# Five weight splits, a one-hot and a context remainder on GpSimd, and second-layer keys and final values as rounded products, in a two-layer cross-attention kernel

## The chip, the cores and the metric

The kernel runs on one core of one Trainium2 chip. The metric is the device time of one execution in microseconds (us). Of the kernel before, three runs are shown.

## The reference, cut to what matters

There are 16 sequences of 512 tokens by 256 channels, each with a context of 64 rows by 256 channels. Layer 0 attends with 16 heads to the three context rows around each token's index; layer 1 is a softmax attention over all 64 context rows, followed by a layer norm.

```python
# layer 0
q = split(rmsnorm(x_tokens, gamma_q) @ Wq.T); kn = rmsnorm(ctx, gamma_kv)
k = split(kn @ Wk.T); v = split(kn @ Wv.T)
mask = abs(ctx_pos - ctx_index_per_token) <= 1
w = square(relu(q @ k.T / sqrt(hd))); w = where(mask, w, 0)
x = x_tokens + ((w / max(w.sum(-1), EPS_DEN)) @ v) @ Wo.T
# layer 1
q = gelu(x @ Wq + bq); k = gelu(ctx @ Wk + bk); v = gelu(ctx @ Wv + bv)
x = (softmax(q @ k.T) @ v) @ Wf + bf + x
out = (x - mean) * rsqrt(var + LN_EPS) * ln_gamma + ln_beta
```

The kernel applies Wf to the values of the context rows ahead of the attention (the "final values", v @ Wf + bf), and the softmax weights to those.

## The kernel before

Each engine has its own stream of instructions, written out by hand in the order of execution; semaphores tie the streams together. No planner orders anything.

**Head.** Once for all sequences, the 16 x 64 context rows are projected: eight tiles of layer-0 keys and values (`keys_values0(t)`), second-layer keys `k1T` in four blocks (`keys1(n, e)`: half n of the context, half e of the channels), second-layer values `v1T` in four blocks (`values1(n, e)`), and the final values in four pairs of tiles (`final_values(pair)`). ScalarE (ACT) scales and rounds the keys and values of layer 0 (`round_keys_values`), VectorE (DVE) makes their remainders (`keys_values_remainder`), and the results cross partitions by DMA.

**Steps.** Then a software pipeline runs over s = 1 to 16, in which five sequences are in work: e (load and split of x), a (layer-0 queries, picking keys), f (weights and picking values), b (output projection, layer-1 queries and scores), n (softmax, output, layer norm). The step with f = 0 (s = 2) and the step with f = 1 (s = 3) also hold the last of the head's work: second-layer values and keys, and the final values.

**Rounded products.** A float32 matrix product is done in one of two ways. Either plain (`mm` on float32 operands, which the profile shows as two matrix instructions for each call), or by `product` (L530): both operands are split into a rounded part (type float32r) and a remainder, and three float32r matmuls are added: high x high, low x high, high x low. Before the change, `keys1` (L513) and `final_values` (L560) are plain; queries, projections, `values1` and most of `keys_values0` are rounded products.

**Splits.** A split is two instructions: a rounding copy, then a subtraction. On VectorE before the change: the one-hot of sequence 0 (L1285, L1315), the remainder of the second half of the context (L1325), the Wv split (L1334 to L1336), and in the step f = 0 the splits of Wo and Wq of layer 1 (L1393 to L1400). GpSimd (POOL) makes the remainders of x (`split_x_lo`, L387), the later one-hots (L421), the sum of two attention parts (`pair_sum`, L429), the zeroing of the shifted key buffers (`clear_shifted`, L365), the context scales (`context_scale`, L376), and the layer norm's gamma and beta.

**Waits around the change.** TensorE (PE) waits for the second context remainder at L640, for the Wv split at L690, for both layer-1 weights at L716, and for `att_ready` (L729) before the second half of the queries of sequence 1. VectorE's `attend(f, 0)` and `attend(f, 1)` (L1305) release `att_ready`; GpSimd's `pair_sum` waits for the second of them. The sync queue (SP) moves the final values to their place in `final_rows` (L289), over a buffer in which the raw weights lie, and loads x for the third sequence behind it.

Of the kernel before, what the change touches and what calls it, by code (L numbers as in the profile page):

```python
# [7 lines left out]
P = 128  # L8
# [16 lines left out]
def xattn_pair(nc: bass.Bass, xT, x, ctx, ctxT, idx, vectors, wq0T, wk0T, wv0T, wo0T,  # L25
# [9 lines left out]
    with es:  # L35
# [34 lines left out]
        wf_raw = sb("wf_raw", [P, DC, D])  # L70

# [43 lines left out]
        ct_lo = (o_lo, xp_lo)  # L115
        v1T = bufs[:, 1:3, :]
# [43 lines left out]
        twice_ready = sem("twice_ready")  # L160
        pair_ready, last_pair = sem("pair_ready"), sem("last_pair")
# [30 lines left out]
        def f32_view(t):  # L192
            return t.bitcast(f32)
# [55 lines left out]
        def _(sp):  # L249
# [39 lines left out]
            def final_rows(group):  # L289

                sp.wait_ge(vf_copied, 2 * group + 2)
                for half in range(2):
                    for odd in range(2):
                        sp.dma_start(vfd[half * K:(half + 1) * K, 8 * group + odd:8 * group + 8:2, :],
                                     vfn[odd * K:(odd + 1) * K, 4 * group:4 * group + 4, :]).then_inc(vfd_in, 16)
# [65 lines left out]
        def _(pool):  # L361
# [28 lines left out]

            context_scale(0)
            pool.wait_ge(wkv_ready, 2)
            split_x_lo(0)
            context_scale(1)
            split_x_lo(1)
# [24 lines left out]

            def build_onehot(a):  # L421

                pool.wait_ge(idx_in, 16 * a + 16)
                pool.wait_ge(cst_in, 16)
                if a > 1:
                    pool.wait_ge(vg_mm, 3 * (a - 1))
                G.tensor_scalar(onehot[:, a % 2, :], idx_ring[:, a % RING, :], pos, None, ALU.is_equal).then_inc(onehot_ready, 1)  # L427
# [27 lines left out]
            def step(e, a, f, b, n):  # L455
                if a is not None and f is not None:
                    build_onehot(a)
                if n is not None:
                    norm_factors(n)
                    scale_gamma(n)  # L460
                if f is not None:
                    pair_sum(f)
                if e is not None and e > 1:
                    split_x_lo(e)
                if n is not None:
                    scale_beta(n)
                    write_rows(n)
# [41 lines left out]
        def _(pe):  # L509
# [10 lines left out]

            def context_sums():

                pe.wait_ge(ctx_sq_ready, 1)
                pe.wait_ge(ones_set, 1)
                for t in range(4):
                    for c in range(DC):
                        last = mm(ps[:, SUMS_BANK, t:t + 1], ctx_sq[:, c, t * P:(t + 1) * P], ones[:, 0:1], start=(c == 0), stop=(c == DC - 1))
                last.then_inc(cms_mm, 1)
# [31 lines left out]
            def final_values(pair):  # L560

                for t in (2 * pair, 2 * pair + 1):
                    for c in range(DC):
                        last = mm(ps[:, VF_BANKS[pair], (t % 2) * D:(t % 2 + 1) * D], v1T[:, c, t * P:(t + 1) * P], wf_raw[:, c, :],  # L564
                                  start=(c == 0), stop=(c == DC - 1))
                last.then_inc(vf_mm, 1)
# [73 lines left out]
            pe.wait_ge(ct_lo_ready, 2)  # L640
# [11 lines left out]
            keys1(0, 1)  # L652
            pe.wait_ge(ctxT_in[1], 16)
            keys1(1, 0)

            def step(e, a, f, b, n):
# [3 lines left out]
                if f == 1:  # L660
                    pe.wait_ge(vf_copied, 1)
                    final_values(2)
# [26 lines left out]
                if f == 0:  # L689
# [4 lines left out]
                    keys1(1, 1)  # L694
# [16 lines left out]
                if b is not None:  # L711
# [3 lines left out]
                    if b == 0:  # L715
                        pe.wait_ge(w1_ready, 2)  # L716
# [35 lines left out]
                if b is not None:  # L752
                    queries1(0)
# [7 lines left out]
                if f == 0:  # L761
                    pe.wait_ge(wf1_in, 16 * 2)
                    final_values(0)
# [482 lines left out]
        def _(dve):  # L1246
# [38 lines left out]
            def build_onehot(a):  # L1285

                dve.wait_ge(idx_in, 16 * a + 16)
                V.tensor_scalar(onehot[:, a % 2, :], idx_ring[:, a % RING, :], pos, None, ALU.is_equal).then_inc(onehot_ready, 1)
# [25 lines left out]
            dve.wait_ge(cst_in, 16)  # L1314
            build_onehot(0)  # L1315
# [9 lines left out]
            context_remainder(1)  # L1325
# [7 lines left out]
            dve.wait_ge(wv1_in, 16)  # L1333
            V.tensor_copy(v1_hi[:, :, :], raw["v1"]).then_inc(v1_hi_ready, 1)  # L1334
            dve.wait_ge(v1_hi_ready, 1)
            V.tensor_tensor(v1_lo[:, :, :], raw["v1"], f32_view(v1_hi[:, :, :]), ALU.subtract).then_inc(v1_ready, 1)  # L1336

            def step(e, a, f, b, n):
# [32 lines left out]
                if n is not None:  # L1371
# [3 lines left out]
                    i.then_inc(stats_ready, 1)  # L1375
                if f is not None:
# [16 lines left out]
                if f == 0:  # L1393
                    dve.wait_ge(w1_in, 16 * 2)
                    for t in range(2, 6):
                        dve.wait_ge(kv_in[t], 32)
                    for i, name in enumerate(("o0", "q1")):
                        V.tensor_copy(w_hi[name][:, :, :], raw[name]).then_inc(w1_hi_ready, 1)
                        dve.wait_ge(w1_hi_ready, i + 1)
                        V.tensor_tensor(w_lo[name][:, :, :], raw[name], f32_view(w_hi[name][:, :, :]), ALU.subtract).then_inc(w1_ready, 1)  # L1400
# [253 lines left out]
```

## Time and profile before

| | |
|---|---|
| median of three runs | 340.69 us (340.58 to 340.76) |
| profiled execution | 340.69 us, span of the core 338.9 us |
| PE, PEld | 324.2 us (96% of the span), 238.9 us (70%) |
| DVE | 287.2 us (85%) |
| ACT | 250.3 us (74%) |
| POOL | 231.9 us (68%) |
| HBM | read 25.14 MB, written 8.39 MB |

How to read it: the span is what the core's records cover; the execution's time has some 1.8 us around it. A busy share is an average over stages; PE is matmul, PEld the load of weights beside it. DVE is VectorE, ACT ScalarE, POOL GpSimd, SP the sync engine, whose queue only issues transfers. L12 is line 12 of the kernel before. Matmul durations overlap each other, so the time that one costs is read from the distance between starts, or from the chain of waits, which lists the time each piece takes up.

### The profile page before, as it was taken

The page shows a single profiled execution, that of the slowest core. Times are in us where ns is not written, and L with a number is a line of the kernel's source. Part 1 is how long each engine was busy: PE and PEld are TensorE (multiplying, and loading weights), DVE is VectorE, ACT ScalarE, POOL GpSimd, SP SyncE. Part 2 cuts the span into 40 slices and gives each one's busy share as a digit, 9 for nine tenths or more (in the row PEclk, how much of TensorE's full clock was granted, in tenths as well). Part 3 has the DMA queues.
Part 4 walks back from the last instruction along what each step waited for, and adds up shares of the span by engine and source line. Part 5 has one row for each costly group of instructions (what it writes and reads, how often), then busy time and mean ns, then how long its engine had stood idle before and what let it go on. Part 6 is the DMA issues. An engine that isn't in the chain of part 4 may idle for free.

```text
span 338.9 us, 5711 instructions
## 1 busy us (share of the span) xinstructions
PE 324.2 (96%) x1914; PEld 238.9 (70%) x1914; DVE 287.2 (85%) x456; ACT 250.3 (74%) x598; POOL 231.9 (68%) x233
## 2 busy tenths in 40 slices
PE   8999999999999999999999999999999999999980
PEld 3675778868686878676768687777778686867750
DVE  2789598888888888898989989898888888889766
ACT  4798523587878796969696969697888878785752
POOL 4416170246979696979888797979797979765414
PEclk9999999999999999999999999999999999999996
DMA  7986735934343433426161717162525343110103
GB/s 233 390 263 192 199 113 125 253 90 132 86 181 98 162 118 132 148 95 185 65 215 62 218 62 214 67 202 78 190 88 166 100 147 100 50 62 0 64 0 124
DMA packets 30268, 46.34 MB, mean 137 GB/s; under 512 B 2400, under 2 KB 16736, under 8 KB 30240
## 3 DMA queue, kind: packets, MB, share of 16 engines
q1 hardware_dynamic: 27264, 37.86, 36.9%
q0 software_dynamic: 2016, 7.34, 5.3%
q10 hardware_dynamic: 960, 0.79, 0.7%
q8 instruction: 15, 0.25, 0.3%
q14 instruction: 13, 0.11, 0.1%
HBM read 25.14 MB, written 8.39 MB: 99 GB/s over the span
## 4 chain that ended last, share of the span: by engine, by line
PE 79%; DVE 11%; ACT 5%; DMA 2%; issue 2%; ACTq 0%; DVEq 0%
PE ps L532 12%; PE ps L533 12%; PE ps L534 12%; PE ps L583 7%; PE ps L610 6%; PE ps L577 6%; PE ps L782 4%; PE ps L668 4%; PE ps L703 4%; PE ps L749 4%; DMA vfd<-wv0T 2%; PE ps L564 2%; PE ps L673 1%; PE ps L792 1%; DVE kv L1261 1%
## 5 line engine op out<-in xcount | busy, mean ns | idle before, releaser
L1297 DVE TENSOR_TENSOR qkp<-ps,bufs 128x1024 f32<-128x1024 f32 x48 | 56.0, 1218 | 9.5 <-ACT bufs L1039 8.1
L443 POOL TENSOR_TENSOR bufs<-bufs,lng_twice 128x1024 f32<-128x1024 f32 x14 | 33.7, 2409 | 26.7 <-ACT bufs L1078 24.6
L432 POOL TENSOR_TENSOR qkp<-qkp 128x1024 f32<-128x1024 f32 x15 | 36.0, 2398 | 21.6 <-DVE qkp L1308 21.6
L389 POOL TENSOR_TENSOR x_lo<-x_ring,x_hi 128x1024 fp32r<-128x1024 f32 x16 | 38.2, 2388 | 8.1 <-ACT x_hi L1035 8.1
L1116 ACT ACTIVATE xp_hi<-bufs 128x512 fp32r<-128x512 f32 x28 | 17.7, 632 | 31.9 <-DVE bufs L1385 31.9
L1308 DVE TENSOR_TENSOR qkp<-ps,wn 128x1024 f32<-128x1024 f32 x31 | 37.6, 1214 | 3.8 <-PE ps L583 3.8
L448 POOL TENSOR_TENSOR bufs<-bufs,lnb_row 128x1024 f32<-128x1024 f32 x14 | 33.5, 2396 | 0.1
L1039 ACT ACTIVATE bufs<-ps 128x512 f32<-128x512 f32 x32 | 19.2, 602 | 14.3 <-PE ps L534 14.3
L532 PE MATMUL ps<-x_hi,wh_q 128*128 128x512 f32 x64 | 26.6, 416 | 0.1
L1046 ACT ACTIVATE bufs<-bufs 128x256 f32<-128x256 f32 x64 | 25.6, 407 | 0.0
L1078 ACT ACTIVATE bufs<-ps,nbias,half_rstd 128x256 f32<-128x256 f32 x52 | 25.2, 566 | 0.4
L533 PE MATMUL ps<-x_hi,wl_q 128*128 128x512 f32 x64 | 25.2, 393 | 0.0
L534 PE MATMUL ps<-x_lo,wh_q 128*128 128x512 f32 x64 | 25.0, 390 | 0.0
L427 POOL TENSOR_SCALAR onehot<-idx_ring,cst 128x512 fp32r<-128x512 int32 x15 | 24.0, 1600 | 0.6
L532 PE MATMUL ps<-xp_hi,wh_q 128*128 128x512 f32 x60 | 23.8, 397 | 0.1
L610 PE MATMUL ps<-qkp,cst 128*32 128x384 f32 x256 | 24.0, 492 | 0.0
L534 PE MATMUL ps<-xp_lo,wh_q 128*128 128x512 f32 x60 | 23.5, 391 | 0.0
L532 PE MATMUL ps<-o_hi,wh_o 128*128 128x512 f32 x60 | 23.5, 391 | 0.0
L533 PE MATMUL ps<-xp_hi,wl_q 128*128 128x512 f32 x60 | 23.4, 390 | 0.0
L533 PE MATMUL ps<-o_hi,wl_o 128*128 128x512 f32 x60 | 23.4, 389 | 0.0
L534 PE MATMUL ps<-o_lo,wh_o 128*128 128x512 f32 x60 | 23.4, 389 | 0.0
L1385 DVE TENSOR_TENSOR bufs<-ps,x_ring 128x512 f32<-128x512 f32 x28 | 19.2, 686 | 3.5 <-PE ps L534 3.5
(257 smaller groups left out, 921.0 us busy)
## 6 DMA issues: line engine op xcount, KB each, us to landing
x_ring<-xT SPq DMA_DIRECT2D x16, 512.0 KB, 3.5
bufs<-x SPq DMA_DIRECT2D x16, 512.0 KB, 5.0
out<-bufs POOLq DMA_DIRECT2D x14, 512.0 KB, 3.3
idx_ring<-idx SPq DMA_DIRECT2D x16, 256.0 KB, 3.8
wkv_lo<-kv SPq DMA_DIRECT2D x32, 126.0 KB
kvs<-kv SPq DMA_DIRECT2D x30, 126.0 KB
vfd<-bufs SPq DMA_DIRECT2D x8, 256.0 KB, 4.7
qkp<-ctxT SPq DMA_DIRECT2D x2, 512.0 KB, 6.6
```

The costliest lines, as they stand in the source:

```text
L389: G.tensor_tensor(x_lo[:, :, :], x_ring[:, e % RING, :, :], f32_view(x_hi[:, :, :]), ALU.subtract).then_inc(xl_ready, 2)
L432: G.tensor_tensor(att[:, 1, :, :], att[:, 0, :, :], att[:, 1, :, :], ALU.add).then_inc(pair_ready, 1)
L443: G.tensor_tensor(zo, zn, lng_twice[:, :].unsqueeze(1).broadcast_to([P, TT, D]), ALU.mult).then_inc(zg_ready, 1)
L448: G.tensor_tensor(zo, zo, lnb_row[:, :].unsqueeze(1).broadcast_to([P, TT, D]), ALU.add).then_inc(zo_ready, 1)
L532: mm(o, hi, m_hi, start=start, stop=False)
L533: mm(o, lo, m_hi, start=False, stop=False)
L534: last = mm(o, hi, m_lo, start=False, stop=stop)
L610: i = mm(ps[32 * j:32 * j + 32, 0, 0:SHIFTS * P].rearrange("p (s t) -> p s t", s=SHIFTS), sum_sel[:, g, :], qk[:, :, g, j * P:(j + 1) * P] ...
L1046: A(x_rows[:, j, :], x_rows[:, j, :], ACT.Square, scale=FLOOR_SCALE, accum_out=floor[:, a % 2, j:j + 1]).then_inc(floor_ready, 1)
L1078: i = A(zn[:, j, :], out_rows(j), ACT.Identity, bias=nbias[:, j:j + 1], scale=half_rstd[:, j:j + 1])
L1297: V.tensor_tensor(qk[:, s, :, :], ps[:, bank0:bank0 + 2, :], q0, ALU.mult).then_inc(qk_ready, 1)
L1308: V.tensor_tensor(dst.rearrange("p a (h d) -> p (a h) d", d=HD), picked(bank0).rearrange("p a (h d) -> p (a h) d", d=HD), wn[:, s, :, :].r ...
```

## The change

The diff, cut to its core (declarations of semaphores are left out):

```diff
...
         wf_raw = sb("wf_raw", [P, DC, D])
+        wk1_hi = sb("wk1_hi", [P, DC, D], f32r)
+        wk1_lo = sb("wk1_lo", [P, DC, D], f32r)
...
         ct_lo = (o_lo, xp_lo)
+        v1T_hi, v1T_lo = (o_hi, xp_hi), (o_lo, xp_lo)
+        wf_hi, wf_lo = wk1_hi, wk1_lo
         v1T = bufs[:, 1:3, :]
...
         twice_ready = sem("twice_ready")
         pair_ready, last_pair = sem("pair_ready"), sem("last_pair")
...
                 sp.wait_ge(vf_copied, 2 * group + 2)
+                if group == 1:
+                    sp.wait_ge(w1_ready, 2)
                 for half in range(2):
...
+            def build_onehot(a):
+                pool.wait_ge(idx_in, 16 * a + 16)
+                pool.wait_ge(cst_in, 16)
+                if a > 1:
+                    pool.wait_ge(vg_mm, 3 * (a - 1))
+                G.tensor_scalar(onehot[:, a % 2, :], idx_ring[:, a % RING, :], pos, None, ALU.is_equal).then_inc(onehot_ready, 1)
+            def context_remainder():
+                pool.wait_ge(ct_hi_ready, 2)
+                G.tensor_tensor(ct_lo[1][:, :, :], ctxT_sb[:, :, 512:1024], f32_view(ct_hi[1][:, :, :]), ALU.subtract).then_inc(ct_lo_second, 1)
+            def split_wk1():
+                pool.wait_ge(wk1_in, 16)
+                G.tensor_scalar(wk1_hi[:, :, :], raw["k1"], 1.0, None, ALU.mult).then_inc(wk1_hi_ready, 1)
+                pool.wait_ge(wk1_hi_ready, 1)
+                G.tensor_tensor(wk1_lo[:, :, :], raw["k1"], f32_view(wk1_hi[:, :, :]), ALU.subtract).then_inc(wk1_ready, 1)
+            def split_wf():
+                pool.wait_ge(wf1_in, 16 * 2)
+                pool.wait_ge(k1_mm, 4)
+                G.tensor_scalar(wf_hi[:, :, :], wf_raw[:, :, :], 1.0, None, ALU.mult).then_inc(wf_hi_ready, 1)
+                pool.wait_ge(wf_hi_ready, 1)
+                G.tensor_tensor(wf_lo[:, :, :], wf_raw[:, :, :], f32_view(wf_hi[:, :, :]), ALU.subtract).then_inc(wf_ready, 1)
+            def split_w1(i, name):
+                pool.wait_ge(w1_in, 16 * 2)
+                for t in (2 + 2 * i, 3 + 2 * i):
+                    pool.wait_ge(kv_in[t], 32)
+                G.tensor_scalar(w_hi[name][:, :, :], raw[name], 1.0, None, ALU.mult).then_inc(w1_hi_ready, 1)
+                pool.wait_ge(w1_hi_ready, i + 1)
+                G.tensor_tensor(w_lo[name][:, :, :], raw[name], f32_view(w_hi[name][:, :, :]), ALU.subtract).then_inc(w1_ready, 1)
+            def split_second_values(c):
+                pool.wait_ge(v1_copied, 2 * DC)
+                G.tensor_scalar(v1T_hi[1][:, c, :], v1T[:, c, 512:1024], 1.0, None, ALU.mult).then_inc(second_hi, 1)
+                pool.wait_ge(second_hi, c + 1)
+                G.tensor_tensor(v1T_lo[1][:, c, :], v1T[:, c, 512:1024], f32_view(v1T_hi[1][:, c, :]), ALU.subtract).then_inc(second_split, 1)
+            def split_v1():
+                pool.wait_ge(wv1_in, 16)
+                G.tensor_scalar(v1_hi[:, :, :], raw["v1"], 1.0, None, ALU.mult).then_inc(v1_hi_ready, 1)
+                pool.wait_ge(v1_hi_ready, 1)
+                G.tensor_tensor(v1_lo[:, :, :], raw["v1"], f32_view(v1_hi[:, :, :]), ALU.subtract).then_inc(v1_ready, 1)
             context_scale(0)
...
             split_x_lo(0)
+            pool.wait_ge(wq0_ready, 1)
+            build_onehot(0)
+            context_remainder()
+            split_wk1()
             context_scale(1)
+            split_v1()
             split_x_lo(1)
...
-            def build_onehot(a):
-                pool.wait_ge(idx_in, 16 * a + 16)
-                pool.wait_ge(cst_in, 16)
-                if a > 1:
-                    pool.wait_ge(vg_mm, 3 * (a - 1))
-                G.tensor_scalar(onehot[:, a % 2, :], idx_ring[:, a % RING, :], pos, None, ALU.is_equal).then_inc(onehot_ready, 1)
             def pair_sum(f):
...
                     scale_gamma(n)
+                if f == 0:
+                    split_w1(0, "o0")
+                    split_wf()
                 if f is not None:
                     pair_sum(f)
+                if f == 0:
+                    split_second_values(0)
+                    split_second_values(1)
                 if e is not None and e > 1:
                     split_x_lo(e)
+                if f == 0:
+                    split_w1(1, "q1")
                 if n is not None:
...
+            def split_keys1(n, e):
+                i = 2 * n + e
+                for c in range(DC):
+                    cols = slice(e * P, (e + 1) * P)
+                    product(ps[:, K1_BANKS[i], :], wk1_hi[:, c, cols], wk1_lo[:, c, cols], ct_hi[n][:, c, :], ct_lo[n][:, c, :],
+                            c == 0, c == DC - 1, k1_mm)
             def context_sums():
...
+                n = pair // 2
                 for t in (2 * pair, 2 * pair + 1):
+                    tokens = slice((t % 4) * P, (t % 4 + 1) * P)
                     for c in range(DC):
-                        last = mm(ps[:, VF_BANKS[pair], (t % 2) * D:(t % 2 + 1) * D], v1T[:, c, t * P:(t + 1) * P], wf_raw[:, c, :],
-                                  start=(c == 0), stop=(c == DC - 1))
+                        last = product(ps[:, VF_BANKS[pair], (t % 2) * D:(t % 2 + 1) * D], v1T_hi[n][:, c, tokens], v1T_lo[n][:, c, tokens],
+                                       wf_hi[:, c, :], wf_lo[:, c, :], c == 0, c == DC - 1)
                 last.then_inc(vf_mm, 1)
...
             pe.wait_ge(ct_hi_ready, 2)
-            pe.wait_ge(ct_lo_ready, 2)
+            pe.wait_ge(ct_lo_second, 1)
             pe.wait_ge(kv_lo_done, 2 * 2 + 2)
...
             head_sums(0)
-            keys1(0, 1)
+            pe.wait_ge(wk1_ready, 1)
+            split_keys1(0, 1)
             pe.wait_ge(ctxT_in[1], 16)
-            keys1(1, 0)
+            split_keys1(1, 0)
...
                     pe.wait_ge(vf_copied, 1)
+                    pe.wait_ge(second_split, DC)
                     final_values(2)
...
                         values1(0, i)
-                    keys1(1, 1)
+                    split_keys1(1, 1)
                 if n is not None:
...
                     if b == 0:
-                        pe.wait_ge(w1_ready, 2)
+                        pe.wait_ge(w1_ready, 1)
                     for i in (1, 0):
...
                 if b is not None:
+                    if b == 0:
+                        pe.wait_ge(w1_ready, 2)
                     queries1(0)
...
                 if f == 0:
-                    pe.wait_ge(wf1_in, 16 * 2)
+                    pe.wait_ge(wf_ready, 1)
+                    pe.wait_ge(first_split, DC)
                     final_values(0)
...
-            def build_onehot(a):
-                dve.wait_ge(idx_in, 16 * a + 16)
-                V.tensor_scalar(onehot[:, a % 2, :], idx_ring[:, a % RING, :], pos, None, ALU.is_equal).then_inc(onehot_ready, 1)
+            def split_first_values(c):
+                dve.wait_ge(v1_mm, DC)
+                dve.wait_ge(v1_copied, c + 1)
+                V.tensor_copy(v1T_hi[0][:, c, :], v1T[:, c, 0:512]).then_inc(first_hi, 1)
+                dve.wait_ge(first_hi, c + 1)
+                V.tensor_tensor(v1T_lo[0][:, c, :], v1T[:, c, 0:512], f32_view(v1T_hi[0][:, c, :]), ALU.subtract).then_inc(first_split, 1)
...
             keys_values_remainder(0)
-            dve.wait_ge(cst_in, 16)
-            build_onehot(0)
             dve.wait_ge(wq0_in, 16)
...
             keys_values_remainder(1)
-            context_remainder(1)
             for t in range(2, 4):
...
                 keys_values_remainder(t)
-            dve.wait_ge(wv1_in, 16)
-            V.tensor_copy(v1_hi[:, :, :], raw["v1"]).then_inc(v1_hi_ready, 1)
-            dve.wait_ge(v1_hi_ready, 1)
-            V.tensor_tensor(v1_lo[:, :, :], raw["v1"], f32_view(v1_hi[:, :, :]), ALU.subtract).then_inc(v1_ready, 1)
             def step(e, a, f, b, n):
...
                     i.then_inc(stats_ready, 1)
+                if f == 0:
+                    for c in range(DC):
+                        split_first_values(c)
                 if f is not None:
...
                     attend(f, 1, DOWN, 0, att_flat(1))
-                if f == 0:
-                    dve.wait_ge(w1_in, 16 * 2)
-                    for t in range(2, 6):
-                        dve.wait_ge(kv_in[t], 32)
-                    for i, name in enumerate(("o0", "q1")):
-                        V.tensor_copy(w_hi[name][:, :, :], raw[name]).then_inc(w1_hi_ready, 1)
-                        dve.wait_ge(w1_hi_ready, i + 1)
-                        V.tensor_tensor(w_lo[name][:, :, :], raw[name], f32_view(w_hi[name][:, :, :]), ALU.subtract).then_inc(w1_ready, 1)
                 if a is not None and f is not None:
...
```

What it does: (1) `keys1(0, 1)`, `keys1(1, 0)`, `keys1(1, 1)` and all four `final_values` become rounded products; this needs Wk, Wf and `v1T` of layer 1 split. (2) GpSimd builds one-hot 0, makes the second context remainder, and splits Wk, Wv, Wo, Wf and Wq of layer 1 and the second half of `v1T`. (3) VectorE loses the one-hot, the remainder and three weight splits, and gains the split of the first half of `v1T`, ahead of `attend(0, 0)`. (4) PE, SP and GpSimd get waits for these.

## Rows read from the trace of the kernel before

**Rows 1.** The page: busy time by engine, and the chain that ended last.
```profile
PE 324.2 (96%) x1914; PEld 238.9 (70%) x1914; DVE 287.2 (85%) x456; ACT 250.3 (74%) x598; POOL 231.9 (68%) x233
...
PE 79%; DVE 11%; ACT 5%; DMA 2%; issue 2%; ACTq 0%; DVEq 0%
```

**Rows 2.** Busy time by stretch: us, PE, PEld, DVE, ACT, POOL, granted clock, DMA.
```profile
100.00:200.00 100.00, 100.00 (x627) 74.22 (x626) 88.61 (x137) 82.18 (x203) 85.50 (x81) 1.00 0.41 134
```

**Rows 3.** The chain of waits, first 90 us: start, us, piece.
```profile
37.61 1.72 PE ps L517 x4
39.33 0.48 PE ps L583 x4
...
41.05 1.22 DVE qkp L1308
...
48.39 1.73 PE ps L564 x8
...
53.47 0.87 PE ps L668 x8
...
54.67 1.73 PE ps L564 x8
56.40 0.23 PE ps L532
```

**Rows 4.** PE's instructions in order: start, us, shape, [idle before, releaser].
```profile
20.93 0.47 PE L532 MATMUL ps<-wkv_hi,xp_hi 128*128 128x512 f32 x1 [0.79 <-DVE kv L1261]
...
34.58 0.50 PE L532 MATMUL ps<-o_hi,v_hi 128*128 128x512 f32 x1 [0.27 <-DVE v_lo L1336]
```

**Rows 5.** DVE's instructions in order.
```profile
14.48 0.60 DVE L1288 TENSOR_SCALAR onehot<-idx_ring,cst 128x512 fp32r<-128x512 int32 x1
...
15.53 0.87 DVE L1321 SCALAR_TENSOR_TENSOR wl_q<-vfd,vec,wh_q 128x256 fp32r<-128x256 f32 x2
...
32.91 0.52 DVE L1334 CAST v_hi<-vfd 128x512 fp32r<-128x512 f32 x1
33.47 1.05 DVE L1336 TENSOR_TENSOR v_lo<-vfd,v_hi 128x512 fp32r<-128x512 f32 x1
...
42.63 2.77 DVE L1400 TENSOR_TENSOR wl_o<-vfd,wh_o 128x512 fp32r<-128x512 f32 x1
...
45.77 0.69 DVE L1400 TENSOR_TENSOR wl_q<-vfd,wh_q 128x512 fp32r<-128x512 f32 x1
```

**Rows 6.** POOL's instructions in order.
```profile
12.42 2.38 POOL L389 TENSOR_TENSOR x_lo<-x_ring,x_hi 128x1024 fp32r<-128x1024 f32 x1 [1.09 <-ACT x_hi L1035]
...
22.87 1.01 POOL L385 TENSOR_TENSOR crs<-cmean,minus_half 128x4 f32<-128x4 f32 x1
...
30.37 2.78 POOL L367 TENSOR_SCALAR wkv_lo<-minus_half 128x1024 fp32r<-128x1024 f32 x1
33.13 1.74 POOL L427 TENSOR_SCALAR onehot<-idx_ring,cst 128x512 fp32r<-128x512 int32 x1
42.34 2.50 POOL L432 TENSOR_TENSOR qkp<-qkp 128x1024 f32<-128x1024 f32 x1 [7.47 <-DVE qkp L1308]
```

**Rows 7.** POOL by line and shape: count, busy us, mean ns, idle before.
```profile
L427 POOL TENSOR_SCALAR onehot<-idx_ring,cst 128x512 fp32r<-128x512 int32 x15 | 24.0, 1600 | 0.6
...
L473 POOL TENSOR_TENSOR x_lo<-bufs,x_hi 128x512 fp32r<-128x512 f32 x1 | 1.3, 1292 | 4.0 <-DVE x_hi L1470 4.0
```

**Rows 8.** ACT's instructions in order.
```profile
24.01 0.67 ACT L1028 ACTIVATE kv<-ps,crs 64x512 fp32r<-64x512 f32 x1
...
30.75 0.49 ACT L1089 ACTIVATE s_sb<-ps 128x384 f32<-128x384 f32 x1
31.27 0.69 ACT L1007 ACTIVATE k1T<-ps,vec 128x512 f32<-128x512 f32 x1
```

**Rows 9.** SP's queue in order of issue.
```profile
53.48 6.80 SPq L294 DMA_DIRECT2D vfd<-bufs  x8
61.77 0.38 SPq L262 DMA_DIRECT2D x_ring<-xT  x1
```

More of the change, by code:

```diff
@@ L160, in xattn_pair @@
         twice_ready = sem("twice_ready")
+        wf_hi_ready, wf_ready, first_hi, first_split, second_hi, second_split = map(sem, (
+            "wf_hi_ready", "wf_ready", "first_hi", "first_split", "second_hi", "second_split"))
+        ct_lo_second, wk1_hi_ready, wk1_ready = map(sem, ("ct_lo_second", "wk1_hi_ready", "wk1_ready"))
         pair_ready, last_pair = sem("pair_ready"), sem("last_pair")
```

## The prediction

> **What bounds the kernel now.** I read the page first: PE is busy 96% of the span, and 79% of the chain that ended last is PE [rows 1]. By stretch, PE is busy 100.00 of the 100 us from 100 to 200, at granted clock 1.00 (2.4 GHz), with DVE at 88.61 and POOL at 85.50 [rows 2]. So from some 56 us to the tail, what PE does in a step sets the time of the step, and the change leaves those steps alone. It can only shift the moment at which PE arrives there. I therefore read the chain of waits, then each engine in order of time, up to one landmark: the first PE instruction of the queries of sequence 2, at 56.40 us [rows 3]. Whatever PE gains or loses by then is passed on to the end one for one. The profiled execution took 340.69 us, 1.8 us more than its span, and the median of the runs is the same 340.69, so no correction is needed.
>
> **What the change takes off PE.** Plain keys cost 1.72 us for a block of two float32 products, four instructions [rows 3]. A rounded 128x512 instruction costs 0.23 us (the first at 56.40) [rows 3], so six of them cost 1.37: 0.35 saved, three blocks, 1.05 us. Plain final values cost 1.73 us a pair [rows 3]; four rounded instructions of 256 columns cost 0.48 [rows 3], so twelve cost 1.42 to 1.44: 0.3 saved, four pairs, 1.2 us. Two stalls of PE belong to DVE work that leaves: 0.79 us before 20.93, and 0.27 before 34.58 [rows 4]. Together 3.3 us. Some 0.4 more could go around 47 us, where DVE comes late because of the 2.77 us subtraction. These 3.7 us are the most to be had. The rest is about what PE then meets.
>
> **GpSimd's prices.** A two-input instruction on 128x512 takes 1.29 us [rows 7], about 1.26 without its start. A one-input instruction of float32 does not occur at that size. From below I bound it by the two-input one, 1.26; from above by the one-hot on 128x512, whose mean is 1.60 and whose longest shown is 1.74 [rows 6, 7]. I take half of the 1024-column `clear_shifted` (2.78 [rows 6]) and a little start: 1.42, as that is float32 too. With 0.08 for the wait between the two instructions, a split costs 2.76 us.
>
> **Head.** DVE's one-hot, 14.48 to 15.08, ran while POOL subtracted x (12.42 to 14.80) [rows 5, 6]. Without it the Wq scaling starts there in its place, and waits for the same 14.80, so the Wq split ends at about 16.07 instead of 16.40 (15.53 + 0.87 [rows 5]). POOL then builds the one-hot (1.60) and the second remainder (2.38, as the x subtraction): 16.1 + 1.6 + 2.4 = 20.1. PE reached that wait at 20.93 - 0.79 = 20.14 [rows 4], so it goes on at once: 0.78 ahead. Behind these, POOL splits Wk (to 22.87) and only then computes the second context scale, which ended at 22.87 + 1.01 = 23.88 [rows 6], its small multiply starting 1.29 before that end; now 24.16. ACT waits for it and begins rounding tile 4 at 24.2 instead of 24.01 [rows 8], and everything behind moves by 0.2: `s_sb` from 30.75 to 30.95, the keys' copy from 31.27 to 31.45 [rows 8], ending 32.1. POOL's Wv split fits before it has x of sequence 1 (26.9 against 28.2) and costs nothing.
>
> PE, ahead, now ends its keys at 30.75 and must wait for `s_sb` (31.45) and, after the transposes, for the copy of the keys that frees its bank: queries of sequence 1 start at 32.13. From there 6 + 12 + 6 instructions of 0.23: values end at 36.24, keys at 37.6 (before: 39.33 [rows 3]). PE is 1.7 ahead. So part of the 3.3 is caught by ACT's unchanged chain.
>
> **First values against GpSimd.** This is the step that decides. DVE's four instructions (copy, subtract, twice) may start at 36.28, in a gap where it idled before. POOL, after `clear_shifted` and one-hot 1 (each 0.1 to 0.2 later than 33.15 and 34.87 [rows 6]), splits Wo and Wf at that very time. The rows show that the two engines shut each other out: the DVE subtraction with both inputs in SBUF took 2.77 us from 42.63, where POOL's `pair_sum` ran 42.34 to 44.84, and ended 0.56 after it; the same instruction alone took 0.69 [rows 5, 6]. A one-input DVE instruction also waited: 0.60, ending 0.28 after POOL's x subtraction, and the copy of 32.91 ended 0.28 after POOL's 33.15 [rows 5, 6]. So I let them alternate: POOL rounding Wo to 36.42, DVE copy 36.70, POOL 37.96, DVE subtract 38.5, POOL rounding Wf 39.9, DVE copy 40.2, POOL 41.45, DVE subtract 42.0. Only then comes `attend(0, 0)`, to 43.2, and `attend(0, 1)`, to t = 44.4; before, that ended at 41.05 + 1.22 = 42.27 [rows 3]. PE needs the first at 37.6 + 0.48 + 0.48 + 2.73 = 41.3 and stands 1.9 us.
>
> Here the Trainium skill can be set against a row. Its page "SBUF — State Buffer", section "Who interferes with whom", says that the pair is an exclusive lock held for the full instruction when DVE has two SBUF inputs and GpSimd reads SBUF. Against POOL's one-input one-hot (33.13 to 34.87) that would end DVE's Wv subtraction at 35.4; it ended at 34.52 [rows 5, 6]. By the rule the sum stays with the alternation; by that row it would be the second case below.
>
> **Second values.** `pair_sum` starts behind t: 44.45 + 2.4 = 46.85. Then POOL splits the second half of `v1T`, two splits, 5.5: 52.4, in general t + 8.0. PE, which has caught up by then (head sums end about 50.5), waits for it before `final_values(2)`, a wait that did not exist: 52.43 + 1.42 + 0.87 + 0.33 + 1.42 = 56.47, where 0.87 and 0.33 are the transposes (53.47 to 54.67) [rows 3]. Against 56.40 that is 0.07 late: the gain is 44.46 - t. Nothing is left of the 3.7.
>
> **What queues behind.** On POOL, x of sequence 2 is subtracted to 54.8 (PE wants it at 56.4), Wq split to 57.7, one-hot 2 to 59.3; PE wants that after 24 instructions of 0.23 and two groups of 0.48, at 62.9. SP's second `final_rows` now also waits for Wq, 57.7; its four transfers take half of 6.80 us, to 61.1, and the load behind them went out at 61.77 [rows 9]. All hidden, by 0.6 us at the least. The dropped 2.77 us on DVE is no gain beyond this, since DVE is not what PE waits for there any more.
>
> **Forecast:** 340.69 + 0.07 = 340.8 us. Its own range, 340.0 to 341.5, is a cast of 1.26 to 1.54.
>
> **Rivals.**
> A. Partial exclusion. POOL's one-input instructions hold DVE up by only 1.05 - 0.69 = 0.36 us [rows 5]. Then DVE's first subtraction still waits for POOL's two-input one (38.5), but its second pair ends at 40.2; `attend` ends at 41.45 and t = 42.65: gain 1.8, 339.0 us. For it: 34.52. Against it: the copy of 32.91, which waited.
> B. No exclusion that matters. DVE is done at 38.3, t = 40.75, PE is never held at `att_ready`; gain 3.5 to 3.7, 337.1 us. Against it the 2.77 us; for it only that the two streams could fall into each other's gaps.
> C. Slower: GpSimd's rounding copies cost what the one-hot costs or more. Each 0.1 us on that instruction comes five times in the path (Wk before the context scale, Wo and Wf before DVE's turns, twice in the second values), 0.5 us. At 1.74 it is 5 x 0.32 = 1.6 us: 340.8 + 1.6 = 342.4 us. It is measurably slower from 1.54 on. For it: the one-hot's 1.60 [rows 7]; against it: the clear's rate.
> A price that only the skill has: the "GPSIMD Engine Reference", section "Elementwise — side-by-side cycle accounting", gives 769 ns for 512 elements in a tight loop as the best case. By that the same alternation would give an estimated 338.1 us; no row here shows a one-input instruction at that rate.
> That the change does not do what it says to PE (a rounded product dearer than 0.23 an instruction) I leave out: hundreds of them stand in the profile.
>
> **Chances.** Forecast's case 42%, A 22%, B 14%, C 22%. This kernel's measurement can tell about 0.2%, 0.68 us, from no change. Faster than that: A, B and the forecast's edge, 0.41. Within: 0.33. Slower: C and the other edge, 0.26. Low end: between B and A, 337.6; high end at C's 342.3.
>
> **What would show it.** Right: DVE's two subtractions of the first values take over 1.2 us each, PE idles before the second half of sequence 1's queries and before `final_values(2)`, with a GpSimd line as releaser of the latter, and the queries of sequence 2 start between 55.7 and 57.2. Rounding copies on POOL read 1.3 to 1.5 us. The 0.79 us stall is gone. Wrong: these subtractions at 0.69 (B), the second alone short (A), copies of 1.6 us and more (C), or a step of the later loop longer than before, for which I see no reason.

## The result, and the profile after

The changed kernel takes 339.54 us (median of six runs, 339.43 to 340.92) against 340.73 us (340.58 to 341.2) for the kernel before on the same chip: ratio 0.997, 95% interval 0.996 to 0.998. That is 1.2 us less, faster by a little more than the 0.2% that can be told from no change. The forecast was 340.8, no difference. The longest of the six, 340.92, had the lowest mean granted TensorE clock, 0.985 against 0.989 to 0.993.

The page of the changed kernel, busy time and chain, to be held against [rows 1]:

```profile
PE 322.3 (95%) x1936; PEld 240.3 (71%) x1936; DVE 283.6 (84%) x452; ACT 250.4 (74%) x598; POOL 255.7 (76%) x249
...
PE 79%; DVE 8%; ACT 5%; POOL 2%; issue 2%; DMA 2%; SPq 1%; ACTq 0%; POOLq 0%
```

POOL is busy 24 us more, DVE 3.6 less, PE 1.9 less, and for the first time POOL stands in the chain, with 2%. The later steps are as before: PE is busy all of the 100 us from 100 to 200 (compare [rows 2]):

```profile
100.00:200.00 100.00, 100.00 (x627) 74.47 (x626) 88.99 (x139) 81.64 (x203) 85.42 (x83) 1.00 0.40 134
```

So the difference must be there when PE reaches the landmark. The chain of waits of the changed kernel (start, us, piece), from the first values to it, against [rows 3]:

```profile
37.06 1.42 DVE o_hi L1363
...
40.59 2.36 DVE qkp L1385 x2
...
43.01 2.40 POOL qkp L483
45.42 1.47 POOL xp_hi L435
...
46.96 1.30 POOL xp_lo L437
48.26 1.46 POOL xp_hi L435
...
49.80 1.28 POOL xp_lo L437
...
51.21 0.36 PE ps L599
...
52.87 0.87 PE ps L739 x8
...
55.51 0.23 PE ps L599
```

The landmark (the first instruction of the queries of sequence 2) is at 55.51 instead of 56.40: 0.89 us gained, and the spans, 337.9 and 338.9, differ by about as much. The chain runs as the prediction described it: DVE's first values, `attend`, `pair_sum`, four POOL instructions on the second values, then PE. What PE waits for on the way (PE in order of time; the brackets give idle time and releaser), against [rows 4]:

```profile
20.41 0.47 PE L599 MATMUL ps<-wkv_hi,xp_hi 128*128 128x512 f32 x1 [0.24 <-issue]
...
31.86 0.55 PE L744 MATMUL ps<-cst,s_sb 128*128 128x128 f32 x3 [0.41 <-ACT s_sb L1163]
32.66 0.47 PE L599 MATMUL ps<-x_hi,wh_q 128*128 128x512 f32 x1 [0.26 <-ACT k1T L1081]
...
51.21 0.36 PE L599 MATMUL ps<-wk_hi,xp_hi 128*128 128x256 f32 x1 [1.54 <-POOL xp_lo L437]
```

The stall of 0.79 us is down to 0.24, the one of 0.27 is gone, and three new ones have come: 0.41 for `s_sb`, 0.26 for the copy of the keys, 1.54 before `final_values(2)`. The wait for `att_ready`, forecast at 1.9 us, is missing: PE came to it 0.5 us later than forecast, and `attend(0, 0)`, the first of the two in the row of 40.59, was done by about 41.8 instead of 43.2. Why, DVE's rows show (in order of time), and POOL's beside them; both answer to [rows 5, 6]:

```profile
37.06 1.41 DVE L1363 CAST o_hi<-bufs 128x512 fp32r<-128x512 f32 x1 [2.10 <-PE ps L601]
38.50 0.69 DVE L1365 TENSOR_TENSOR o_lo<-bufs,o_hi 128x512 fp32r<-128x512 f32 x1
39.11 0.83 DVE L1363 CAST o_hi<-bufs 128x512 fp32r<-128x512 f32 x1
39.98 0.69 DVE L1365 TENSOR_TENSOR o_lo<-bufs,o_hi 128x512 fp32r<-128x512 f32 x1
40.59 2.35 DVE L1385 TENSOR_TENSOR qkp<-ps,wn 128x1024 f32<-128x1024 f32 x2
```

```profile
35.32 1.49 POOL L429 TENSOR_SCALAR wh_o<-vfd 128x512 fp32r<-128x512 f32 x1
36.90 1.29 POOL L431 TENSOR_TENSOR wl_o<-vfd,wh_o 128x512 fp32r<-128x512 f32 x1
38.55 2.00 POOL L421 TENSOR_SCALAR wk_hi<-wf_raw 128x512 fp32r<-128x512 f32 x1 [0.36 <-PE ps L601]
40.63 1.29 POOL L423 TENSOR_TENSOR wk_lo<-wf_raw,wk_hi 128x512 fp32r<-128x512 f32 x1
```

DVE's first copy, 1.41 us, ends 0.28 after POOL's subtraction (38.19): it waited out the whole instruction. But the second copy and the second subtraction, at 39.11 and 39.98, ran while POOL rounded Wf (38.55 to 40.55), at 0.83 and 0.69. The forecast had them wait for that instruction and the next. The exclusion also worked the other way: POOL's rounding of Wf began 0.05 us behind DVE's first subtraction (38.50) and took 2.00 us, where the same rounding of Wo took 1.49.

### The profile page after: what moved, and what is told of

Its sections match the earlier page's. It is cut to its first block, busy times and chain, and to the rows that moved or that the text cites. A ratio compares the mean times of both kernels' runs of the same rounds, so it can differ in the third digit from the quotient of the medians.

```text
span 337.9 us, 5772 instructions
## 1 busy us (share of the span) xinstructions
PE 322.3 (95%) x1936; PEld 240.3 (71%) x1936; DVE 283.6 (84%) x452; ACT 250.4 (74%) x598; POOL 255.7 (76%) x249
## 4 chain that ended last, share of the span: by engine, by line
PE 79%; DVE 8%; ACT 5%; POOL 2%; issue 2%; DMA 2%; SPq 1%; ACTq 0%; POOLq 0%
PE ps L599 12%; PE ps L600 12%; PE ps L601 12%; PE ps L652 7%; PE ps L646 6%; PE ps L679 5%; PE ps L856 4%; PE ps L739 4%; PE ps L774 4%; PE ps L820 4%; DMA x_ring<-xT 2%; PE ps L686 2%; PE ps L744 1%; PE ps L866 1%; DVE qkp L1385 1%
## 5 line engine op out<-in xcount | busy, mean ns | idle before, releaser
L406 POOL TENSOR_SCALAR onehot<-idx_ring,cst 128x512 fp32r<-128x512 int32 x16 | 25.5, 1591 | 2.2 <-DVE wl_q L1396 1.6
L1424 DVE TENSOR_TENSOR o_lo<-ps,o_hi 128x512 fp32r<-128x512 f32 x28 | 18.0, 686 | 4.7 <-ACT o_hi L1171 4.7
```

## The experiments

The chips differ by a few tenths: the kernel before took 341.03 us beside experiments 1 to 4, and 341.19 beside 5 to 8. Experiment 9 is a single execution. Differences below are between medians of the same chip; the intervals of the ratios are some 0.003 wide (1 us), so a difference of 0.2 to 0.3 us is not settled by the medians, and what is said of it rests on one profiled execution each.

**1. Only the moved work.** Keys and final values stay plain float32, and the splits that they need are left away.

```diff
-            pe.wait_ge(wk1_ready, 1)
-            split_keys1(0, 1)
+            keys1(0, 1)
...
-                        last = product(ps[:, VF_BANKS[pair], ...], v1T_hi[n][:, c, tokens], ...)
+                        last = mm(ps[:, VF_BANKS[pair], ...], v1T[:, c, t * P:(t + 1) * P], wf_raw[:, c, :], ...)
...
-            split_wk1()
...
-                    split_wf()
...
-                    split_second_values(0)
-                    split_second_values(1)
...
-                        split_first_values(c)
```

> Keys and final values stay plain float32; only the moved work remains (one-hot 0, second context remainder, Wv, Wo, Wq splits on GpSimd). Theory 1: the changed kernel's gain of 1.15 us comes from the moved work alone, and the rounded products cost more than they save, because their splits make TensorE wait (1.54 us before final_values(2), 0.7 us at s_sb and the keys' copy). By that, queries of sequence 1 start at 32.3, no wait on a GpSimd line, queries of sequence 2 at 54.7 us (changed kernel 55.34, before 56.05): 338.8 us or lower, faster than the changed kernel by 0.5 to 0.9. Rival: the products' saved 2.3 us of TensorE are what brought the gain; then this one is 340.2 us or more, slower than the changed kernel.

Measured: 339.46 us, ratio 0.9953 (0.9935 to 0.9971), 1.57 under before; the changed kernel is 1.2 to 1.3 under. No wait of PE on a POOL line, and the landmark (chain of waits):

```profile
31.80 0.33 PE ps L735 x3
32.13 0.44 PE ps L594
...
53.12 1.73 PE ps L626 x8
54.85 0.23 PE ps L594
```

At 54.85 against 55.51 it is ahead of the changed kernel by 0.66, though PE still pays 1.72 and 1.73 us for the plain blocks. The queries of sequence 1 start at 32.13, 0.5 before those of the changed kernel, though the two blocks of keys in front of them are plain: what the rounded blocks save is gone by then. (The Wk split is missing here too, and with it its delay of the context scale; this run does not part the two.) The rival, that the products brought the gain, falls. The absolute 338.8 was too low by 0.6. No run tells which of the moved pieces brings how much: in the kernel before they stand behind the stalls of 0.79 and 0.27 us [rows 4] and, by its chain, behind the 2.77 us subtraction of 42.63 [rows 5].

**2. Final values plain, keys rounded.**

```diff
-                    split_wf()
...
-                    split_second_values(0)
-                    split_second_values(1)
...
-                        last = product(ps[:, VF_BANKS[pair], ...], v1T_hi[n][:, c, tokens], ...)
+                        last = mm(ps[:, VF_BANKS[pair], ...], v1T[:, c, t * P:(t + 1) * P], wf_raw[:, c, :], ...)
...
-                    pe.wait_ge(second_split, DC)
...
-                        split_first_values(c)
```

> Of the change, the final values stay plain (no split of Wf and of the second layer's values, on either engine); keys stay rounded products. Theory 1: no wait before final_values(2), attend(0,0) not delayed; four pairs cost 0.3 us each more, 1.2 us, and 1.6 to 1.8 us of waiting go: 339.0 us, 0.4 to 0.6 under the changed kernel's 339.5. Rival (products bring the gain): 340.5 to 340.8 us.

Measured: 339.58 us, 0.9959 (0.9945 to 0.9973), 1.45 under before. The landmark is at 54.96, against 55.51 in the changed kernel. So the 1.2 us that the rounded final values save are spent again; by the landmark some is lost on top, but the medians (1.45 here, 1.2 to 1.3 for the changed kernel) don't settle that.

**3. Keys plain, final values rounded.**

```diff
-            split_wk1()
...
-            pe.wait_ge(wk1_ready, 1)
-            split_keys1(0, 1)
+            keys1(0, 1)
...
-            split_keys1(1, 0)
+            keys1(1, 0)
...
-                    split_keys1(1, 1)
+                    keys1(1, 1)
```

> Of the change, the keys stay plain (no split of Wk); final values stay rounded products. Theory 1: the first two blocks' 0.7 us fall into the wait for s_sb and the keys' copy, and without the Wk split the context scale ends 2.8 us earlier, so ScalarE starts tile 4 at 24.0 instead of 24.55. Only the third block's 0.35 us stays, against 0.5 won on ScalarE: 339.3 to 339.6 us, no slower than the changed kernel. Rival: three blocks cost 1.05 us, 340.6 us.

Measured: 339.61 us, 0.9955 (0.9942 to 0.9968), 1.42 under before: no slower than the changed kernel, so the three blocks' 1.05 us are not in its gain. Its profiled execution can't be held against the others in the head; why is told in the last section.

**4. ScalarE rounds the second values.**

```diff
             def split_second_values(c):
-                pool.wait_ge(v1_copied, 2 * DC)
-                G.tensor_scalar(v1T_hi[1][:, c, :], v1T[:, c, 512:1024], 1.0, None, ALU.mult).then_inc(second_hi, 1)
...
                     copy_q0(a, 1)
+                    if f == 0:
+                        for c in range(DC):
+                            act.wait_ge(v1_copied, 2 * DC)
+                            A(v1T_hi[1][:, c, :], v1T[:, c, 512:1024], ACT.Copy).then_inc(second_hi, 1)
```

> Everything of the change, but ScalarE instead of GpSimd rounds the second half of the second-layer values (two copies of 0.6 us, behind its copy of the second query half, where it idled 4.66 us). Theory 1: takes 3.1 us off GpSimd's chain, second_split at 48.1, the 1.54 us wait goes: queries of sequence 2 start at 53.6 to 53.8, 337.9 us, 1.6 us under the changed kernel. Rival: the wait is only shown there and another (the sum for the transposes, or DVE) takes its place: 339.2 us or more.

Measured: 338.32 us, 0.9911 (0.9897 to 0.9926), 2.71 under before and 1.4 to 1.5 more than the changed kernel. POOL's chain in order of time:

```profile
42.80 2.41 POOL L481 TENSOR_TENSOR qkp<-qkp 128x1024 f32<-128x1024 f32 x1 [1.09 <-DVE qkp L1387]
45.17 2.56 POOL L435 TENSOR_TENSOR xp_lo<-bufs,xp_hi 128x512 fp32r<-128x512 f32 x2
```

The second values are done at 47.73 instead of 51.07. PE's wait of 1.54 us has gone and none took its place. Now the rounded products do pay: against the first experiment, with plain ones, it is 1.1 us.

**5. The changed kernel again,** as the reference on the chip of 6 to 8.

> The changed kernel itself, on the chip of the three beside it, as their reference: 0.9 to 1.2 us under the kernel before (ratio 0.9965), queries of sequence 2 at 55.3 to 55.5 us.

Measured: 339.9 us, 0.9966 (0.9953 to 0.9979), 1.29 under before.

**6. The Wo split moved behind x of sequence 2,** so that only the Wf split meets DVE's first values.

```diff
-                    split_w1(0, "o0")
                     split_wf()
...
                 if f == 0:
+                    split_w1(0, "o0")
                     split_w1(1, "q1")
```

> The changed kernel with GpSimd's split of Wo moved behind its subtraction of x of sequence 2. Only the Wf split is left beside VectorE's four instructions on the first values. Theory 1 (VectorE waits out GpSimd's two-input instruction whole, and its one-input instruction only for some 0.4 us): VectorE's first copy, 1.41 us, falls to 0.42 to 0.5; attend(0, 1) ends near 42.0 instead of 42.94, and as the second values follow it by 8.1 us, the wait before final_values(2) shrinks by the same 0.9: 338.6 to 338.9 us. Rival (the two engines alternate in strict turns, as predicted): the last subtraction still waits for the second half of the Wf split and nothing is won, 339.5 us.

Measured: 339.39 us, 0.9948 (0.9936 to 0.9961), 0.5 under the changed kernel. DVE in order of time, and the one POOL instruction beside it:

```profile
36.87 0.43 DVE L1363 CAST o_hi<-bufs 128x512 fp32r<-128x512 f32 x1 [2.09 <-PE ps L601]
...
37.94 0.42 DVE L1363 CAST o_hi<-bufs 128x512 fp32r<-128x512 f32 x1
38.39 1.11 DVE L1365 TENSOR_TENSOR o_lo<-bufs,o_hi 128x512 fp32r<-128x512 f32 x1
39.43 2.34 DVE L1385 TENSOR_TENSOR qkp<-ps,wn 128x1024 f32<-128x1024 f32 x2
...
38.35 1.50 POOL L421 TENSOR_SCALAR wk_hi<-wf_raw 128x512 fp32r<-128x512 f32 x1 [3.19 <-PE ps L601]
```

The first copy falls from 1.41 to 0.43. The last subtraction meets POOL's one-input instruction at its very start and loses 0.42 of that instruction's 1.50. `attend(0, 1)` ends at 41.77 (42.82 in experiment 5, 40.47 + 2.35), and the wait of PE shrinks with it, from 1.54 to 0.60:

```profile
50.04 0.36 PE L599 MATMUL ps<-wk_hi,xp_hi 128*128 128x256 f32 x1 [0.60 <-POOL xp_lo L437]
```

Strict turns, as predicted, would have left both as they were.

The queries of sequence 2 start 1.06 us earlier than in experiment 5 (54.18 against 55.24, by PE's instructions in order), but the profiled span is only 0.6 us shorter, and the median 0.5. The edit costs something elsewhere. With the Wo split behind x, POOL ends the Wq split at 57.93 instead of 56.14; the transfers of `final_rows`, which the change had made wait for that split, go later, and so does the load of x behind them. The chain of waits, and PE in order of time at its end:

```profile
56.63 1.30 POOL wl_q L431
...
61.17 4.79 DMA x_ring<-xT
...
66.02 1.06 ACT x_hi L1109
67.08 0.28 ACT scT L1208
```

```profile
67.41 0.44 PE L866 MATMUL ps<-cst,scT 128*128 128x128 f32 x2 [0.42 <-ACT scT L1208]
```

ScalarE, busy with the late x, holds up PE by 0.42 us, a wait that experiment 5 doesn't have: 1.06 - 0.42 = 0.64, about what the span shows.

**7. Both edits.**

> ScalarE rounds the second values, and the Wo split is moved. Theory 1: with the wait before final_values(2) gone already, an earlier attend(0, 1) has nothing left to release; equal to the version with ScalarE's rounding alone within 0.2 us (ratio 0.991). Rival: the exclusion costs of its own, and another 0.9 us go.

Measured: 338.25 us, 0.9912 (0.99 to 0.9925), the ratio of experiment 4. With the wait gone, an earlier `attend(0, 1)` releases nothing: here the exclusion costs only through that wait. The late load of experiment 6 is not met, since without the two roundings POOL ends the Wq split at 55.23.

**8. Both, and the context scale between the two instructions of the Wk split.**

```diff
-            split_wk1()
+            split_wk1(0)
             context_scale(1)
+            split_wk1(1)
```

> As the version with both edits, with the second context scale computed between the two instructions of the Wk split, so that it ends at 23.9 instead of 24.46. Theory: ScalarE's chain (roundings, s_sb, copy of the keys) is what catches TensorE at 31 to 32 us; it moves by 0.45 to 0.55, queries of sequence 1 start at 32.1 instead of 32.66, and all behind by as much: 0.4 to 0.5 us under the version with both edits. Rival: TensorE is held there by its own work, no difference.

Measured: 337.97 us, 0.9912 (0.9897 to 0.9928), 0.28 under experiment 7 by the medians, but with the same ratio and wide intervals: a gain that these runs don't settle, and less than the 0.4 to 0.5 expected. Its profiled execution is disturbed in the head as that of experiment 3, so the start at 32.1 could not be read from it. It is the fastest median of all, 3.2 us under before and 1.9 under the changed kernel.

**9. The exclusion by itself.** This program leaves out the whole computation: in each phase GpSimd and VectorE start together, VectorE first with a copy within PSUM.

```diff
+                if p == "one":
+                    G.tensor_scalar(pool_dst[:, 0:n], src[:, 0:n], 1.0, None, ALU.mult).then_inc(pdone, 1)
+                elif p == "two":
+                    G.tensor_tensor(pool_dst[:, 0:n], src[:, 0:n], other[:, 0:n], ALU.subtract).then_inc(pdone, 1)
...
+                V.tensor_copy(ps[:, 1, :], ps[:, 0, :]).then_inc(delay, 1)
+                if d == "cast":
+                    V.tensor_copy(vdst[:, :], vsrc[:, :]).then_inc(ddone, 1)
+                elif d == "sub":
+                    V.tensor_tensor(vdst[:, :], vsrc[:, :], vother[:, :], ALU.subtract).then_inc(ddone, 1)
```

> This kernel leaves out the whole computation (its output is zeros) and only measures how VectorE and GpSimd shut each other out. In each phase GpSimd starts a one-input rounding or a two-input subtraction of 512 or 1024 columns, and VectorE, started together with it, first copies 512 columns within PSUM (0.6 us) and then does a copy or a two-input subtraction of 512 columns in SBUF; alone these take 0.42 and 0.69. Theory 1 (the one from the experiment with the Wo split moved): behind GpSimd's two-input instruction VectorE ends 0.28 (copy) or 0.56 (subtraction) after it, so 1.0 to 1.3 us at 512 columns and 2.1 to 2.4 at 1024; beside a one-input one it loses at most some 0.45 us at any length, and where GpSimd has begun 0.6 us earlier, nothing or nearly nothing at 512. Rival (whole instruction exclusive in all pairs): one-input at 512 columns gives VectorE 1.1 to 1.5 us, at 1024 columns 2.4 us or more.

Measured, first DVE in its order of time, then POOL:

```profile
31.54 0.42 DVE L106 CAST vdst<-vsrc 128x512 fp32r<-128x512 f32 x1
...
33.38 0.68 DVE L108 TENSOR_TENSOR vdst<-vsrc,vother 128x512 fp32r<-128x512 f32 x1
...
35.19 0.99 DVE L106 CAST vdst<-vsrc 128x512 fp32r<-128x512 f32 x1
...
39.29 0.76 DVE L106 CAST vdst<-vsrc 128x512 fp32r<-128x512 f32 x1
...
42.38 1.02 DVE L108 TENSOR_TENSOR vdst<-vsrc,vother 128x512 fp32r<-128x512 f32 x1
...
48.47 2.32 DVE L108 TENSOR_TENSOR vdst<-vsrc,vother 128x512 fp32r<-128x512 f32 x1
...
31.02 1.49 POOL L84 TENSOR_SCALAR pool_dst<-src 128x512 fp32r<-128x512 f32 x1 [28.46 <-ACT tiny L71]
...
34.63 1.26 POOL L86 TENSOR_TENSOR pool_dst<-src,other 128x512 fp32r<-128x512 f32 x1 [0.32 <-ACT tiny L71]
...
38.74 2.77 POOL L84 TENSOR_SCALAR pool_dst<-src 128x1024 fp32r<-128x1024 f32 x1 [0.93 <-ACT tiny L71]
...
47.90 2.34 POOL L86 TENSOR_TENSOR pool_dst<-src,other 128x1024 fp32r<-128x1024 f32 x1 [0.66 <-ACT tiny L71]
```

Behind a two-input POOL instruction, DVE's copy ends 0.29 after it (36.18 against 35.89), the subtraction 0.55 after it (50.79 against 50.24); the copy at 1024 columns and the subtraction at 512 gave 0.28 and 0.54. Half a microsecond into a one-input instruction of 512 columns DVE runs at its own 0.42 and 0.68, with a microsecond of POOL's instruction left. At 1024 columns the copy takes 0.76 and ends at 40.05, 1.3 us after POOL began and 1.46 before it ended: so it did not wait for the end. An estimate of when DVE was let in: take 0.29 us from the end of its copy, as behind a two-input instruction. That gives 39.76, 1.02 us after POOL's start; the subtraction of 42.38 gives the same 1.02 with its 0.55 (POOL's instruction began at 41.83). By the same working the last subtraction of experiment 6 was let in 0.60 us after POOL's start, at 512 columns. So the hold grows with the length, about 1 ns a column, and it is not capped at some 0.45 us as the expectation had it. The second round of phases gave the same to 0.01 us. The whole-instruction rival holds for two inputs and falls for one.

## Why the prediction was wrong

The place was right: the head alone, the first values against POOL, `pair_sum`, the second values, PE's wait. One step failed, the one in which DVE's first values meet GpSimd, and some smaller terms were off.

- **PE's savings.** Right. Twelve rounded instructions of 256 columns take 1.43 us (54.08 to 55.51).
- **The rounding copy on POOL.** Taken at 1.42, it costs 1.49 to 1.53, within the bounds. The context scale's end moved to 24.46 (forecast 24.16), 0.1 of it by this copy and 0.2 because the Wq split, and so the one-hot behind it, came later; with it moved `s_sb`, and the queries of sequence 1 started at 32.66, not 32.13. Those are 0.5 us of PE's lead.
- **The head's stall.** The order was right, but `keys_values0(4)` started at 20.41, not 20.15: the Wq split ended at 16.25 instead of 16.07. DVE did not even meet POOL's subtraction there, because its step before ended later than in the trace of before (14.80 against 14.45).
- **First values against GpSimd: the step that failed.** I let every DVE instruction wait for the end of whichever POOL instruction was running, t = 44.4. Measured t = 42.94 (40.59 + 2.35), 1.46 earlier, although the first copy started at 37.06 and not at 36.28. The alternation holds against POOL's two-input subtraction (1.41 us for the copy), not against its one-input rounding, which let DVE's second pair through at 0.83 and 0.69; so that pair ended at 40.67 instead of 42.0. The row that misled me was DVE's copy at 32.91, which happened to end 0.28 after POOL's clear [rows 5, 6]. I read that as a wait to its end. At the hold of experiment 9 (1.0 us for 1024 columns) the clear let go at about 31.4, long before; the copy's 0.52 against 0.42 alone leaves 0.10 us that no run here explains. The row beside it, the subtraction at 33.47 with 0.36 lost, showed what one-input instructions do, and I gave it to rival A at 22%. Rival A's mechanism is what happened, though the instruction that waited out POOL's two-input one was the first copy and not the first subtraction; its t of 42.65 was 0.3 off. Of the signs that I named, both subtractions stood at 0.69, which was the sign of B; but the copies were held, by 0.99 and 0.41 us over their 0.42, and B's t of 40.75 was 2.2 off.
- **The Trainium skill's rule** ("SBUF — State Buffer", section "Who interferes with whom": whoever issues first gets the shared pair for the whole instruction). The traces agree for POOL's two-input instructions, at 0.28 and 0.55 us of DVE behind the end. They don't for one-input ones, where DVE ended 1.46 us before POOL's instruction did (experiment 9); the measurement decides.
- **Second values.** Right: second values done at 51.07, t + 8.1, and the wait that did not exist before is there. The distance from there to the landmark was 0.4 us longer than summed: 0.14 until PE started, and 1.66 us for the first of the two pairs instead of 1.42. With 0.1 for the rounding copies, this adds up: 56.47 - 1.46 + 0.1 + 0.4 = 55.51. It is also why A's t did not bring A's 339.0. (The rule "the gain is 44.46 - t" does not fit its own sum, in which t = 44.4 came out 0.07 late; by that sum it is 44.33 - t, 0.13 less for A and B.)
- **The range** around the forecast was cast from the price of the rounding copy alone. That price stayed within it; the exclusion, on which the sum hung by 1.5 us, stood only in the rivals.
- **What queues behind.** Right for this kernel, nothing showed: the load behind `final_rows` went out at 60.87 (before: 61.77 [rows 9]). The margin was small: experiment 6 delayed the Wq split by 1.8 us and paid 0.42 us for it.
- **Which half of the change pays.** Not asked in the prediction. Experiments 1 to 3 show that the rounded keys and final values brought the changed kernel nothing, and that the moved work alone has all of its gain. They did pay once their preparation was shorter (experiment 4).

## What to carry to other kernels

An edit that shortens the bounding engine must be priced together with the chain that prepares its operands: here 2.3 us saved on TensorE bought nothing until two of the preparing instructions went from GpSimd to ScalarE (experiment 4), and then they were worth 1.1 us. When two engines exclude each other, look for each kind of instruction in the trace separately, and don't take one end-time coincidence for a wait: compare the duration with the same instruction alone. And when work moves back in a queue, look at what is released behind it: experiment 6 won 1.06 us at one place and lost 0.42 at a load that had become late.

## What the runs showed of the hardware that I had not expected

GpSimd does not always hold VectorE off for as long as it runs. A one-input instruction of 512 columns runs for 1.49 us and holds VectorE for some 0.6 (experiment 6), one of 1024 columns runs for 2.77 and holds it for 1.0 (experiment 9); a two-input one of 512 columns runs for 1.26 to 1.29 and holds it to its end. So the slower of the two instructions is the better neighbour. It may be that the hold lasts as long as GpSimd reads; no run shows that. VectorE holds GpSimd off too: behind a subtraction of 0.69 us that had just begun, GpSimd's rounding took 2.00 us instead of 1.49.

In the profiled executions of experiments 3 and 8 the granted TensorE clock fell in the head. The third experiment's stretches, and the same of the changed kernel in experiment 5 (us, PE busy, granted clock, DMA share, GB/s):

```profile
4.00:8.00 4.00, 3.63 (x10) 1.00 0.99 340
8.00:12.00 4.00, 3.56 (x20) 0.90 1.07 393
12.00:16.00 4.00, 4.00 (x9) 0.68 1.09 384
```

```profile
4.00:8.00 4.00, 4.00 (x7) 1.00 0.98 335
8.00:12.00 4.00, 4.00 (x23) 1.00 1.06 384
12.00:16.00 4.00, 4.00 (x14) 1.00 1.09 384
```

In experiment 3 PE had idled 0.37 us before 6.08 and 0.44 us before 10.20 for its operands; the mean grant was then 0.90 and 0.68 of 2.4 GHz, that is part of the time at 1.2, and PE's later work came some 1.2 to 1.3 us later. Experiment 8 was alike (0.33 and 0.45 us, 0.91 and 0.66). Experiment 4, with the second idle stretch alone (0.39 us before 10.23), kept 1.00. The first idle stretch ended with a transfer, and the edits lie behind this part of the head, so I put it down to when the first transfers land; that was not tested. The timed medians of both kernels (339.61, 337.97) don't show it.
